# A vision-transformer tower: dense products placed between parts of the small ones, zero-padded rows, and bounds moved to VectorE

### What is the reference?

```python
h = tok(x, W, b, pos)                        # patches @ W.T, class token in front
xin = layernorm(h)
left, right = shift(xin, 1), shift(xin, -1)
dx = 0.5 * (left + right) - xin
m = tanh((xin + dx * maa_x) @ maa_w1)        # 5 parts of 32
xw, xk, xv, xr, xg = (xin + dx * (maa + m_n @ maa_w2[n]))   # five mixes
r, k, v, g = xr @ Wr, xk @ Wk, xv @ Wv, silu(xg @ Wg)
w = time_decay + tanh(xw @ decay_w1) @ decay_w2
cs = cumsum(-exp(w)); cs_f, cs_b = clip(cs - cs[mid], -60, 60), ...   # cs_b: without its own w
A = tril((r * exp(cs_f)) @ (k * exp(-cs_f)).T) + triu((r * exp(-cs_b)) @ (k * exp(cs_b)).T, 1)
kn = k / max(norm(k), 1e-12)
P = eye + exp(clip(softplus(temp) * (kn @ kn.T), -20, 20))
y = A @ solve(P, v)
h = h + (groupnorm(y) * ln_w + ln_b) * g @ Wo
h = h + ffn(layernorm(h))                    # 192 -> 768 -> 192, gelu
```

### Which lines change?

- TensorE, phase A: the steps are cut into parts. Six parts of the inverse alternate with six of the embedding; parts of the first and second products of the solve alternate with halves of mixes, key norms, the decay's products, means and projections. The gram products come before the last two backward ones, and the order of the rings of PSUM buffers and of ScalarE's copies follows.
- Operands with 32, 64 or 96 rows get zeros up to 128: each mix reads all 128 rows of `m_a` against a weight of its own that is zero outside its 32 rows (`w2a`); `dect` and `dw2` are padded from 64, `kn` and the blocks from 96.
- `clip` and `bound`, which limit the exponents and the gram values, go from GpSimd to VectorE: the clips between the factor's steps, `bound` after the factor's end. Two of VectorE's backward steps come later.

```diff
-        w2a_s = sb("w2a_s", [128, D])
+        w2a_s = sb("w2a_s", [128, 4, D])
...
-                w2, mt, row = (w2a_s, m_a, MR * m) if m < 4 else (w2b_s, m_b, 0)
-                for half in range(2):
-                    last = mm(o[0:HD, half, 0:TC], w2[row:row + MR, HD * half:HD * (half + 1)],
-                              mt[row:row + MR, :], at_tile=(row, 0))
...
+                w2, mt = (w2a_s[:, m, :], m_a) if m < 4 else (w2b_s, m_b)
+                last = mm(apair(key)[0:HD, half, 0:TC], w2[:, HD * half:HD * (half + 1)], mt[:, :])
...
-                for n in range(24 * part, 24 * (part + 1)):
+                for n in range(8 * part, 8 * (part + 1)):
...
+                for part in range(6):
+                    if f is not None:
+                        inverse(f, part)
+                    if c1 is not None:
+                        embed(c1, part)
+                if c1 == 0:
+                    pe.wait_ge(w_loaded, 16 * NW)
                 if c2 is not None:
                     lora_in(c2)
...
+                for half in range(2):
+                    if f is not None:
+                        first_products(f, 0, half, 4)
+                    if c2 is not None:
+                        mix(c2, 0, half)
+                for half in range(2):
+                    if f is not None:
+                        first_products(f, 0, half + 2, 4)
+                    if c3 is not None:
+                        key_norms(c3, half)
+                if c3 is not None:
                     heads(c3, "fwd", 0)
...
+                for half in range(2):
+                    if f is not None:
+                        first_products(f, 1, half, 2)
+                    if c2 is not None:
+                        decay_in(c2, half)
+                if c2 is not None:
+                    mix(c2, 1, 0)
+                    mix(c2, 1, 1)
                 if c3 is not None:
                     heads(c3, "fwd", 1)
...
+                for half in range(2):
+                    if f is not None:
+                        second_products(f, 0, half, 4)
+                    if c1 is not None:
+                        mean(c1, half)
+                for half in range(2):
+                    if f is not None:
+                        second_products(f, 0, half + 2, 4)
+                    if c2 is not None:
+                        mix(c2, 2, half)
                 if c3 is not None:
                     heads(c3, "fwd", 2)
...
+                if c2 is not None:
+                    project(c2, "r", 0)
+                if c3 is not None:
+                    heads(c3, "gram", 0)
+                if c2 is not None:
+                    project(c2, "r", 1)
+                    mix(c2, 3, 0)
+                    mix(c2, 3, 1)
+                if c3 is not None:
+                    heads(c3, "gram", 1)
+                    project_v(c3)
+                    heads(c3, "gram", 2)
+                if f is not None:
+                    apply_a(f, 0)
+                if c2 is not None:
+                    project(c2, "g", 0)
+                if f is not None:
+                    apply_a(f, 1)
+                if c2 is not None:
+                    project(c2, "g", 1)
                 if c3 is not None:
                     heads(c3, "bwd", 1)
                 if c2 is not None:
-                    project(c2, "r")
-                    mix(c2, 3)
+                    mix(c2, 4, 0)
+                    mix(c2, 4, 1)
                 if c3 is not None:
                     heads(c3, "bwd", 2)
...
-            for x in (hbuf_k, blocks_s, xxx_k, xs_k, xv_k, w1_s, dw1_s, wproj4_s):
+            for x in (hbuf_k, blocks_s, xxx_k, xs_k, xv_k, kn_k, w1_s, dw1_s, wproj4_s):
                 nc.vector.memset(x[HD:128], 0.0)
+            for x in (dect_k, dw2_s):
+                nc.vector.memset(x[DDEC:128], 0.0)
...
+            def clip(c, n):
+                x = (ew[:, :, :, :].rearrange("p a b t -> p a (b t)"), cb[:, :, :])[n]
+                dve.wait_ge(cdiff_ready, 2 * c + 1 + n)
+                ts(x, x, -60.0, 60.0, ALU.max, ALU.min).then_inc(clip_ready, 1)
...
+                dve.wait_ge(gram_ready, 6 * (c + 1))
+                for row in (0, TP):
+                    nc.vector.memset(din_m[row:row + SLOT, N1:N2, 0:NSY], 0.0)
+                for x in (din_m[0:SLOT, 0:N1, 0:NSY], din_m[TP:TP + SLOT, 0:N1, 0:NSY], av[:, c % 2, 0:N2, :]):
+                    ts(x, x, float(np.exp(-20.0)), float(np.exp(20.0)), ALU.max, ALU.min).then_inc(gram_clipped, 1)
...
                     update(g, 1)
                     reciprocals(g, 0)
                     factor_end(g)
+                if c3 is not None:
+                    bound(c3)
```

More of the change, by code:

```diff
@@ L71 @@
 DELAY = 2
+GC = 3
 T_A, T_V, T_X, TW = 0, N2, N2 + K, N2 + K + SLOT
@@ L184, in vit_tower @@
         k_s = sa("k_s", [HD, 2, TC])
-        kn = sa("kn", [HD, 2, TC])
+        kn_k = sa("kn", [128, 2, TC])
+        kn = kn_k[0:HD]
         kns = sa("kns", [HD, 2, NB, TP])
@@ L325, in vit_tower @@
             if c2 is not None:
+                ringa.add(("w1", c2), (m_ready, c2 + 1))
                 ringa.add(("mix", c2, 0), (prod_ready, mix_count(c2, 0)))
@@ L334, in vit_tower @@
             if c2 is not None:
+                ringa.add(("mix", c2, 2), (prod_ready, mix_count(c2, 2)))
                 ringa.add(("k", c2), (k_ready, c2 + 1))
-                ringa.add(("mix", c2, 2), (prod_ready, mix_count(c2, 2)))
             if c1 is not None:
@@ L368, in vit_tower @@
             if c3 is not None:
-                add_heads(c3, "bwd", 1)
-                add_heads(c3, "bwd", 2)
+                for d in range(3):
+                    add_heads(c3, "gram", d)
             if f is not None:
@@ L374, in vit_tower @@
             if c3 is not None:
-                for d in range(3):
-                    add_heads(c3, "gram", d)
+                add_heads(c3, "bwd", 1)
+                add_heads(c3, "bwd", 2)
         for i in range(NC + 2):
@@ L462, in _ @@
             sp.dma_start(wtok_s[:, :, :], wtok).then_inc(wtok_loaded, 16)
-            for dst, src in ((blocks_s[0:HD, :, :], blocks), (w1_s[0:HD, :, :], w1), (w2a_s[:, :], w2a), (w2b_s[:, :], w2b),
-                             (dw1_s[0:HD, :, :], dw1), (dw2_s[:, :], dw2), (wproj4_s[0:HD, :, :, :], wkvrg),
+            for dst, src in ((blocks_s[0:HD, :, :], blocks), (w1_s[0:HD, :, :], w1), (w2a_s[:, :, :], w2a), (w2b_s[:, :], w2b),
+                             (dw1_s[0:HD, :, :], dw1), (dw2_s[0:DDEC, :], dw2), (wproj4_s[0:HD, :, :, :], wkvrg),
                              (scan_s[:, :], scanmask), (tri_s[:, :], tri), (ident_s[:, :], ident), (odd_s[:, :], odd),
@@ L548, in two_halves, with embed, mean @@
                 return mm(o, w[:, 1], x[:, 1], False, True)
[L550 to L553, removed]
-                for half in range(2):
[L555 to L565, removed]
+            def embed(c, part):
+                key = ("embed", c)
+                if part == 0:
+                    pe.wait_ge(pat_loaded, 16 * (c + 1))
+                    wait_free(pe, ringa, key)
+                o = apair(key)
+                half = part // 3
+                for f in range(2 * (part % 3), 2 * (part % 3) + 2):
+                    last = mm(o[0:HD, half, 0:PC], wtok_s[:, f, HD * half:HD * (half + 1)], pat[:, f, :],
+                              f == 0, f == FK - 1)
+                if part == 5:
+                    last.then_inc(ringa_made, 1)
+            def mean(c, half):
+                key = ("mean", c)
+                if half == 0:
+                    pe.wait_ge(h_ready, c + 2)
+                    wait_free(pe, ringa, key)
+                last = mm(apair(key)[0:HD, 0, 0:TC], blocks_s[:, 0, :], hbuf_k[:, half, :], half == 0, half == 1)
+                if half == 1:
+                    last.then_inc(ringa_made, 1)
             def var(c):
+                key = ("var", c)
                 pe.wait_ge(sq_ready, c + 1)
-                wait_free(pe, ringa, ("var", c))
-                o = apair(("var", c))
+                wait_free(pe, ringa, key)
+                o = apair(key)
                 mm(o[0:HD, 0, 0:TC], blocks_s[:, 0, :], sq_k[:, 0, :], True, False)
@@ L579, in lora_in, with mix @@
                 two_halves(o[0:MR, 1, 0:TC], w1_s[:, :, 128:128 + MR], xxx_k).then_inc(ringa_made, 1)
-            def mix(c, n):
+            def mix(c, n, half):
                 key, m = ("mix", c, n), MIXES[n]
[L583 to L586, removed]
-                w2, mt, row = (w2a_s, m_a, MR * m) if m < 4 else (w2b_s, m_b, 0)
-                for half in range(2):
-                    last = mm(o[0:HD, half, 0:TC], w2[row:row + MR, HD * half:HD * (half + 1)],
-                              mt[row:row + MR, :], at_tile=(row, 0))
-                last.then_inc(ringa_made, 1)
@@ L593, in decay_in @@
[L593 to L603, removed]
@@ L605, in project @@
-            def project(c, what):
```

(131 more changed lines are left out.)

84 lines of the change are left out of this document (15 added, 69 removed).

### Where does the old version spend its time?

One profiled execution on the slowest core, in us unless ns is written; L12 is line 12 of the kernel. 1 busy time (PEld: TensorE's weight loads), 2 busy tenths in 40 slices (PEclk: granted clock), 3 DMA queues, 4 the chain that ended last, 5 costly groups with the idle time before them and its releaser, 6 DMA issues.

```text
span 1040.8 us, 31474 instructions
## 1 busy us (share of the span) xinstructions
PE 804.1 (77%) x14002; PEld 575.1 (55%) x14002; DVE 613.6 (59%) x1683; ACT 345.7 (33%) x625; POOL 154.9 (15%) x99
## 2 busy tenths in 40 slices
PE   4769766798698588589958957638747889989888
PEld 2335434466466356456636746536625667667666
DVE  7354488667668637954765785672772566662210
ACT  1244525244235222502343252231232231334322
POOL 6010401301301300130230032030000000000000
PEclk9779868667668566765665575565556698899989
DMA  5101201001011010200010040030110021111100
GB/s 154 43 10 44 88 35 45 16 31 45 1 45 46 3 45 2 90 11 3 23 68 3 3 142 4 2 107 3 54 37 12 3 80 37 45 42 33 44 9 17
DMA packets 13870, 39.75 MB, mean 38 GB/s; under 512 B 2261, under 2 KB 5599, under 8 KB 13736
## 3 DMA queue, kind: packets, MB, share of 16 engines
q1 hardware_dynamic: 13736, 37.75, 11.2%
HBM read 23.20 MB, written 14.55 MB: 36 GB/s over the span
## 4 chain that ended last, share of the span: by engine, by line
PE 67%; DVE 18%; issue 8%; ACT 6%; POOL 1%; DVEq 0%; ACTq 0%; POOLq 0%
PE bank L543 38%; PE bank L544 28%; DVE suo L1577 2%; DVE suo L1585 2%; DVE gm L1612 2%; DVE prod L1463 1%; ACT L1278 1%; DVE din_m L1629 1%; ACT kpar L1040 1%; DVE suo L1605 1%; DVE rdiag L1570 1%; DVE xxx L1451 1%; DVE xpad L1436 1%; DVE wv L1631 1%; DVE xv L1484 1%
## 5 line engine op out<-in xcount | busy, mean ns | idle before, releaser
L1577 DVE SCALAR_TENSOR_TENSOR suo<-suo,rdiag 128x342 f32<-128x342 f32 (+5 forms) x360 | 136.9, 421 | 0.4
L544 PE MATMUL bank<-gm 19*19 19x19 f32 (+1 forms) x3072 | 48.2, 205 | 101.3 <-DVE gm L1612 70.4
L1585 DVE TENSOR_TENSOR suo<-suo 128x342 f32<-128x342 f32 (+5 forms) x360 | 107.8, 340 | 0.0
L544 PEld LDWEIGHTS bank<-gm 19*19 19x19 f32 (+1 forms) x3072 | 45.4, 134 | 108.8 <-DVE gm L1612 73.0
L544 PE MATMUL bank<-tx,av 18*19 18x53 f32 x1536 | 78.1, 270 | 21.0 <-ACT tat L1133 17.8
L543 PE MATMUL bank<-xs,wproj_s 128*96 128x296 f32 x192 | 74.1, 546 | 6.1 <-DVE xs L1482 6.0
L544 PEld LDWEIGHTS bank<-tx,av 18*19 18x19 f32 x1536 | 60.0, 131 | 29.4 <-issue 29.2
L1463 DVE SCALAR_TENSOR_TENSOR prod<-bank,chan_s,dx 96x296 f32<-96x296 f32 x80 | 38.2, 517 | 61.2 <-PE bank L544 61.1
L1330 POOL TENSOR_SCALAR din_m<-din_m 32x864 f32<-32x864 f32 x16 | 49.4, 3088 | 142.3 <-ACT av L1098 141.6
L543 PE MATMUL bank<-pat,wtok_s 128*96 128x288 f32 x192 | 60.1, 480 | 11.1 <-DVE bank L1381 11.1
L544 PE MATMUL bank<-av,tx 18*32 18x35 f32 x1536 | 58.8, 239 | 9.5 <-issue 8.5
(11 more groups left out here) (179 smaller groups left out, 1485.9 us busy)
## 6 DMA issues: line engine op xcount, KB each, us to landing
at_spill<-at SPq DMA_DIRECT2D x8, 888.0 KB, 3.9
atc<-at_spill SPq DMA_DIRECT2D x8, 888.0 KB, 5.7
pat<-in_patches SPq DMA_DIRECT2D x8, 864.0 KB, 5.0
h_spill<-hbuf SPq DMA_DIRECT2D x8, 222.0 KB, 4.7
gate_spill<-th SPq DMA_DIRECT2D x8, 222.0 KB, 3.4
y_spill<-yT SPq DMA_DIRECT2D x8, 222.0 KB, 2.3
yin<-y_spill SPq DMA_DIRECT2D x8, 222.0 KB, 2.8
gin<-gate_spill SPq DMA_DIRECT2D x8, 222.0 KB, 3.1
```

What stands on the lines that cost most here:

```text
L544: return nc.tensor.matmul(o, l, r, start=start, stop=stop, tile_position=at_tile)
L1577: stt(out=o_m[:, l, 0:N2 * k].rearrange("p (c i) -> p c i", i=k), in0=s_m[:, l, N2 + k, 0:k].unsqueeze(1).broadcast_to([128, N2, k]), scal ...
L1585: tt(rest, rest, o_m[:, l, 0:N2 * k].rearrange("p (c i) -> p c i", i=k), ALU.subtract).then_inc(fstep, 1)
```

### What were the times without the change?

| what | value |
|---|---|
| median of 3 runs | 1040.07 us (1036.28 to 1047.69) |
| profiled execution | 1042.62 us, its span 1040.8 us |
| mean granted TensorE clock | 0.716 of full |
| TensorE matmul busy | 804.1 us (77%) |
| VectorE busy | 613.6 us (59%) |
| ScalarE busy | 345.7 us (33%) |
| GpSimd busy | 154.9 us (15%) |

### What was predicted before the run?

The prediction took the loop to be bound by TensorE at half clock plus VectorE's tail of factor steps. A higher clock saving 8 us a round, 56 us over seven rounds, gave 1040 - 56 = 984 us, range 935 to 1030.

### Faster or slower?

The kernel now needs 6.4% more time.

The changed kernel takes 1105.61 us (median of 4 runs, 1099.61 to 1111.23) against 1038.17 us before: a ratio of 1.064, 95% interval 1.054 to 1.073. It is slower, by about 67 us. The profiled span is 1109.4 us against 1040.8. Medians here are of all runs and ratios of the fast ones alone (those within 1.5% of the fastest run of their kernel), so the two can differ slightly.

What follows compares the result with a forecast made beforehand.

Steps and rivals of the forecast that it cites:

- The gain has to come from the clock: In the steady rounds: a higher TensorE clock for dense products saves 8 us a round, 56 us over seven rounds.
- Reordered products wait: Steady rounds: clock stays at 0.50, VectorE's added 3 us a round lengthens the tail, products wait; 1060 us, slower 0.08.
- The diff leaves the tail.: Round's end: VectorE's factor steps before the next inverse stay as they were; last mix nearly last, bounds behind factor's end.
- near zero in the sum: Bounds on VectorE: cost less than the wait on GpSimd they remove (65 us in all, mostly while TensorE worked).

### Why was the prediction wrong?

The kernel got 6.4% slower where a gain of 5% was forecast. The main cause is the new order, and neither the padded rows nor VectorE's added work: with these two kept, and every step on TensorE, ScalarE and VectorE whole and back in its old place, the kernel takes 1031.34 us against 1105.61. Most of the loss comes from two places in the order, told below. In what follows, the five products are VectorE's multiplications, one behind each of the five mixes (`prod`); a round ends with VectorE's factorization; and "five rounds" are those behind the first factorization, which last 432.3 us before and 509.6 after.

- **"The gain has to come from the clock" (8 us a round).** The forecast was a higher clock in the steady rounds, and a busy time that falls with it. This step failed. The granted clock averages 0.65 over the five rounds, after as before, and TensorE is busy in them for 383.4 us against 349.5. Only the first part of the execution, up to the end of the first factorization, got a higher clock (0.86 against 0.80); it is 15.4 us shorter, 7 of which the bounds on VectorE give by themselves, and the prediction's sum, which counts rounds, has no term for it. The six pieces of embedding between the parts of the inverse, which were to lift the clock early in a round, ran at 0.50 for 17.9 us in the round of 275.4, with TensorE busy for 17.88 of them. The Trainium skill (TensorE: Matmul & The Clock Gate, section "What's actually happening") says that the clock follows how busy the array was of late; by the profile's busy time this stretch does not bear that out. The old start of a round has eight dense products in a row between two halves of the inverse, and the embedding in one piece. With only that start put back, inverse, these eight products and embedding took 15.0 us at 0.76 in the corresponding round, against 21.9 us (275.4 to 297.3).
- **A faster stretch was taken for a shorter round.** That is the deeper error. The prediction had the loop bound by TensorE at half clock plus VectorE's tail, so that time saved on TensorE would come off the round. With the old start put back alone TensorE was busy for 6.6 us less over five rounds (376.8 against 383.4) and idle for 8.6 us more (134.8 against 126.2), and the kernel took 1112.32 us, no less than the changed one. A round is a chain through TensorE, ScalarE and VectorE; here the time saved on TensorE ahead of a wait turned into waiting.
- **"Reordered products wait" stood only as the other side, at 1060 us.** The forecast of 984 us put these waits at nothing, and they were most of the result: of the 77 us that the five rounds gained in length TensorE is idle for 43. For the other 34 it is busy for longer with the same products; that goes too when the old order is put back (338.2 us busy, with rows and bounds kept), but how it divides between clock and cuts isn't shown. The first wait is that of the decay's second product. The change puts it between the halves of the solve's last second product (the last of three in a round). In the trace TensorE's matmuls come in the order of its list, so this one starts behind a wait for a PSUM buffer that ScalarE and VectorE have to free, though it needs none of that: its operand was written at 517.1, and the buffer that it fills had been read by ScalarE at 544.4. TensorE's timeline after, in the round of 482.1 (start us, us, group, idle before and what ended it; `dect,dw_s` is the decay's product):

```profile
535.58 1.61 PE L547 MATMUL bank<-tx,av 18*19 18x53 f32 x32 [5.76 <-ACT tat L1177]
...
548.87 1.04 PE L547 MATMUL bank<-tx,av 18*19 18x53 f32 x32 [2.56 <-ACT tat L1177]
549.84 1.30 PE L546 MATMUL bank<-dect,dw_s 128*96 128x296 f32 x2
551.07 1.60 PE L547 MATMUL bank<-tx,av 18*19 18x53 f32 x32
552.61 1.30 PE L546 MATMUL bank<-dect,dw_s 128*96 128x296 f32 x2
```

The corresponding stretch of the kernel before, in the round of 444.0:

```profile
498.35 3.02 PE L544 MATMUL bank<-tx,av 18*19 18x53 f32 x64 [1.71 <-ACT tat L1133]
...
504.71 2.29 PE L543 MATMUL bank<-dect,dw_s 64*96 64x296 f32 x4
507.33 3.02 PE L544 MATMUL bank<-tx,av 18*19 18x53 f32 x64 [0.33 <-ACT tat L1133]
```

  From the first of these small groups to the end of the decay's product it takes 8.7 us before (498.35 to 507.00) and 18.3 us after (535.58 to 553.91). The difference is mainly the wait (2.56), the two halves of the solve's product (2.64) and the projection of k, which the change puts between the parts of the second product before (4.58). VectorE's scan waits for the decay, 35.2 us in all after and 5.0 before. With the middle of a round alone put back (mixes, key norms, decay products, means and the projection of k whole, ahead of or behind the solve's products) the kernel takes 1072.25 us. With the end of a round in its old order the kernel takes 1056.97 us, and moving just this one product ahead of the solve's pair brought that down to 1039.23. That move doesn't pay for all the cuts: the five rounds of this kernel still take 455.8 us, and 429.0 with the whole old order, rows and bounds kept. Which cut costs the rest stays open.
- **"The diff leaves the tail."** The prediction kept the tail of VectorE's factor steps, in which TensorE is idle, as it was. Word for word this held and misled: from VectorE's fifth product to the end of the factorization it takes 13.3 or 13.4 us in the first four steady rounds of either kernel. Yet TensorE waits 99.3 us in all for the end of the factorization, and 70.4 before. What changed is what stands ahead of that product. VectorE's last two backward steps now come just ahead of it, and the second of them needs a TensorE product that stands behind the last mix; and ScalarE handles the gram values before it copies `yT` (the solve's result), for which VectorE waits. VectorE's timeline after:

```profile
554.88 1.47 DVE L1557 TENSOR_TENSOR_SCAN csp<-scan_s,ew 96x304 f32<-96x304 f32 x2 [5.28 <-ACT ew L1040]
...
571.01 0.89 DVE L1686 COPY_PREDICATED yT<-odd_s,bank 96x296 f32<-96x296 uint32 x2 [4.27 <-ACT yT L1189]
...
574.16 0.86 DVE L1574 COPY_PREDICATED at<-tri_s,bank 128x296 f32<-128x296 uint32 x2
575.68 0.86 DVE L1574 COPY_PREDICATED at<-tri_s,bank 128x296 f32<-128x296 uint32 x2 [0.67 <-PE bank L547]
576.44 0.94 DVE L1482 SCALAR_TENSOR_TENSOR prod<-bank,chan_s,dx 96x296 f32<-96x296 f32 x2
```

TensorE's last mix and the backward product behind it, after:

```profile
573.71 1.24 PE L546 MATMUL bank<-m_a,w2a_s 128*96 128x296 f32 x4
574.87 0.74 PE L547 MATMUL bank<-re,ke 32*64 32x74 f32 x32
```

VectorE before:

```profile
508.01 1.47 DVE L1524 TENSOR_TENSOR_SCAN csp<-scan_s,ew 96x304 f32<-96x304 f32 x2
...
521.90 0.90 DVE L1653 COPY_PREDICATED yT<-odd_s,bank 96x296 f32<-96x296 uint32 x2 [0.41 <-ACT yT L1145]
...
525.85 0.95 DVE L1463 SCALAR_TENSOR_TENSOR prod<-bank,chan_s,dx 96x296 f32<-96x296 f32 x2 [0.88 <-PE bank L544]
```

  From scan to fifth product it is 17.8 us before and 21.6 after, and over the five rounds 88.2 and 105.4. In each of the five rounds the fifth product starts 1.5 to 3.0 us behind the end of the last mix after, 11 us in all, and less than 0.1 us behind it before. The Trainium skill (TensorE: Matmul & The Clock Gate, section "Architectural detail: the array is 16× 32×32, not 1× 128×128") says that ScalarE and VectorE work strictly first in, first out; the trace agrees, since the last mix ends at 574.95 and its product starts at 576.44, where the last backward step ends. With the end's old order alone put back on the three engines (backward products ahead of the gram products, VectorE's backward steps around its fourth product, ScalarE's copies of `yT` ahead of the gram values) the kernel takes 1056.97 us, 49 less, and TensorE waits 66.4 us in all for the factorization. How those 49 us divide between the three engines' orders was not tried.
- **The bounds, "near zero in the sum".** VectorE had waited 65 us for GpSimd's bounds, and the prediction called that mostly hidden. This held: the kernel before with the bounds alone moved to VectorE takes 1034.25 us, ratio 0.996. In the changed kernel they take VectorE 23.6 us in all (9.6 + 5.1 + 3.7 + 3.6 + 1.6), 3 us a round, for GpSimd's 117. With the bounds alone moved, the first part ends at 181.8 us instead of 189.1, and the five rounds are no shorter (435.5 us against 432.3).

### What carries over to other kernels?

When an engine's in-order list is cut and interleaved, ask of each step what its new neighbours wait for: it now waits for that as well, and so does every engine that starts a chain from it. Find the last point behind which the round's length is fixed (here VectorE's fifth product, 13.4 us ahead of the end) and forecast when that point comes, not how fast the busiest engine runs. Read the price of a reorder from the waits as well as from busy times, and put back one third of it at a time to see which third holds it. When a run comes out even, compare its stretches too: a shorter first part can hide longer rounds.

### What did the runs show of the hardware that was not expected?

- In the round of 275.4 TensorE stayed at 0.50 through 17.9 us in which it was busy without a break, 13.24 of them with dense products of 128 rows (the embedding's 24, in six pieces between parts of the inverse). The rounds of 374.1 and 482.1 of the same execution start with one and the same list, six times 64 small products and four dense ones, behind 15.8 and 14.2 us of idle time. From 374.1 on the clock averages 0.50 up to 378.0 and 0.96 from there to 390.5; from 482.1 on it stays at 0.50 up to 500.0. What decides between the two no run shows.
- For one and the same two-sided bound of 32x864 float32 elements GpSimd took 3088 ns and VectorE 600 ns.
